# VectorE instead of ScalarE copies the first tile's transposed rows out of PSUM

**Profile.** How to read it: one execution, slowest core, us unless ns; L and a number is a source line. 1 busy time by engine, 2 the same in 40 slices (tenths; PEclk the granted TensorE clock), 3 DMA queues, 4 the chain that set the end, 5 groups by cost and what they waited for, 6 DMA issues and landing times.

```text
span 253.1 us, 4955 instructions
## 1 busy us (share of the span) xinstructions
PE 202.8 (80%) x952; PEld 99.0 (39%) x952; DVE 206.2 (81%) x250; ACT 205.7 (81%) x1826; POOL 186.2 (74%) x218
## 2 busy tenths in 40 slices
PE   0377877649768798979988699969864999999866
PEld 0223332223223354444433264435332454454555
DVE  0036999976999999997999889988966979998931
ACT  2026899994999999998989999998798598599921
POOL 5777777777777777777887788888886866899500
PEclk9999999976999999988999999999995899999968
DMA  4467999422221111111001200000100000000000
GB/s 104 127 174 214 323 367 319 101 42 48 43 44 27 31 27 28 26 30 26 16 3 21 30 16 16 17 18 18 19 18 8 1 0 1 3 1 0 0 3 0
DMA packets 10271, 14.61 MB, mean 58 GB/s; under 512 B 4209, under 2 KB 5601, under 8 KB 10242
## 3 DMA queue, kind: packets, MB, share of 16 engines
q1 hardware_dynamic: 6146, 10.10, 12.8%
q0 software_dynamic: 4096, 4.20, 8.4%
HBM read 14.28 MB, written 0.00 MB: 56 GB/s over the span
## 4 chain that ended last, share of the span: by engine, by line
POOL 30%; ACT 26%; PE 25%; issue 10%; DVE 6%; DMA 2%; DVEq 0%
POOL emb L399 23%; ACT product L630 22%; PE t_ps L501 15%; POOL product L411 7%; DVE product L589 4%; PE job_ps L472 2%; ACT product L633 2%; PE t_ps L543 1%; PE job_ps L455 1%; PE job_ps L436 1%; DVE pij L576 1%; DMA emb<-tbl,ids_sb 1%; PE job_ps L462 1%; ACT emb_t L619 1%; DMA ids_sb<-ids 1%
## 5 line engine op out<-in xcount | busy, mean ns | idle before, releaser
L630 ACT ACTIVATE product<-product 128x64 f32<-128x64 f32 x812 | 176.0, 450 | 10.6 <-DVE product L589 10.4
L589 DVE TENSOR_TENSOR product<-t_ps,emb 128x1024 f32<-128x1024 f32 (+4 forms) x156 | 154.5, 1022 | 31.4 <-PE t_ps L501 17.3
L630 ACT ACTIVATION_READ_ACCUMULATOR product<-product 128x1 f32 x812 | 168.8, 365 | 0.0
L501 PE MATMUL t_ps<-k_sb,emb_t 64*128 64x512 f32 (+5 forms) x624 | 149.9, 581 | 21.5 <-DVE product L589 17.8
L399 POOL DMA_INDIRECT emb<-tbl,ids_sb x128 | 121.4, 948 | 38.8 <-issue 36.0
L501 PEld LDWEIGHTS t_ps<-k_sb,emb_t 64*128 64x128 f32 x624 | 55.1, 198 | 70.7 <-issue 54.3
L411 POOL TENSOR_TENSOR product<-product 128x256 f32<-128x256 f32 (+5 forms) x84 | 64.1, 769 | 11.9 <-DVE product L589 7.1
L576 DVE TENSOR_REDUCE pij<-product 128x16 f32<-128x128 f32 (+5 forms) x86 | 61.5, 723 | 5.5 <-POOL product L411 5.5
L619 ACT COPY emb_t<-job_ps 128x128 f32<-128x128 f32 (+1 forms) x28 | 15.5, 554 | 20.4 <-PE job_ps L436 20.3
L436 PE MATMUL job_ps<-ident,emb 128*128 128x128 f32 x64 | 15.0, 330 | 18.0 <-DMA emb<-tbl,ids_sb 15.5
L633 ACT ACTIVATE product<-product 128x64 f32<-128x64 f32 x60 | 26.3, 443 | 2.6 <-DVE product L589 2.5
(11 more groups left out here) (42 smaller groups left out, 50.7 us busy)
## 6 DMA issues: line engine op xcount, KB each, us to landing
emb<-tbl,ids_sb POOLq DMA_INDIRECT x128, 2.5
k_sb<-k_cols SPq DMA_DIRECT2D x2, 496.0 KB, 5.5
k_sb<-k_cols SPq DMA_DIRECT2D x2, 464.0 KB, 5.2
k_sb<-k_cols SPq DMA_DIRECT2D x2, 432.0 KB, 3.6
k_sb<-k_cols SPq DMA_DIRECT2D x2, 400.0 KB, 4.6
k_sb<-k_cols SPq DMA_DIRECT2D x2, 368.0 KB, 4.6
k_sb<-k_cols SPq DMA_DIRECT2D x2, 336.0 KB, 3.2
k_sb<-k_cols SPq DMA_DIRECT2D x1, 608.0 KB, 5.3
```

Of the source, the lines that this page charges most:

```text
L501: done = pe.matmul(t_ps[g % T_BUFFERS][:, half, 0:width], rows[own, m, :], k_sb[own, at:at + width], start=True, stop=True)
L589: done = dve.tensor_tensor(product[g % PRODUCT_BUFFERS][:, 0:2 * width].rearrange("p (h x) -> p h x", h=2), t_ps[g % T_BUFFERS][:, :, 0:wi ...
L630: done = act.activation(terms, terms, ACT.Copy, accum_out=act_ps[:, at:at + 1])
```

**Starting point.**

| | before |
|---|---|
| median of 3 runs | 255.09 us (254.85 to 255.36) |
| the profiled execution, its time / its span | 254.95 us / 253.1 us |
| TensorE matmul busy | 202.8 us (80%) |
| VectorE busy | 206.2 us (81%) |
| ScalarE busy | 205.7 us (81%) |
| GpSimd busy | 186.2 us (74%) |
| the chain that ended last | GpSimd 30%, ScalarE 26%, TensorE 25%, issue 10%, VectorE 6% |
| mean granted clock of TensorE | 0.953 of full |

**Reference program.**

```python
e = jnp.stack([tbl_0[ids[:, 0]], ..., tbl_31[ids[:, 31]]], axis=1)      # 512 x 32 x 64
rows, cols = np.triu_indices(32, k=1)                                   # 496 pairs
p, q = e[:, rows, :], e[:, cols, :]
pij = jnp.einsum('bpe,dpe,bpd->bp', p, kernel, q)                       # 512 x 496
z = pij @ W.T + b                                                       # 512 x 256
h = jnp.concatenate([z, dense_ctx], axis=1)
h = jnp.maximum(h @ W_top1 + b_top1, 0.0)
h = jnp.maximum(h @ W_top2 + b_top2, 0.0)
y = h @ W_top3                                                          # 512 x 1
```

**Patch.** In the first tile the copy of each duo's turned rows out of job_ps goes from ScalarE (where it stood at the sums of the unit two earlier than the transposes' unit) to VectorE, where it stands ahead of the product of the unit at which TensorE turns the duo. Tiles 1 to 3 are as before.

```diff
@@ -241,7 +241,12 @@
 def act_jobs_at(g):
 
     after = [at for at in range(TOTAL) if max(at - JOB_LAG, 0) == g]
-    return [job for at in after for job in jobs_at(at) if signals(job)]
+    return [job for at in after for job in jobs_at(at) if signals(job) and not by_dve(job)]
+
+
+def by_dve(job):
+
+    return job[:2] == ("rows", 0)
 
@@ -583,6 +588,13 @@
                     dve.wait_ge(dve_summed, through(DVE_ORDER, g - PRODUCT_BUFFERS))
+                for job in jobs_at(g):
+                    if by_dve(job):
+                        group = job[2]
+                        per = DUOS // groups_of(0)
+                        dve.wait_ge(job_in_psum, job_number(job) + 1)
+                        dve.tensor_copy(emb_t[0][:, group * per:(group + 1) * per, :].rearrange("p m b -> p (m b)"),
+                                        job_ps[:, 0:per * ROWS]).then_inc(job_done, 1)
                 dve.wait_ge(t_ready, g + 1)
```

**Forecast.** GpSimd's gathers and sums were taken to bound the kernel, cutting earlier gains to about 0.54 us. With 0.2 us sure from ScalarE and part of the rest likely, 0.35 us came off 255.09 us: 254.75 us, range 254.1 to 255.6.

**Effect.** New time over old: 1.0094, so slower.

| | before | with the change |
|---|---|---|
| median, timed side by side | 254.56 us (253.50 to 255.36, 8 runs) | 257.09 us (254.85 to 258.30, 8 runs) |
| the profiled execution, its time / its span | 254.95 us / 253.1 us | 254.85 us / 253.0 us |
| VectorE busy | 206.2 us | 209.8 us |
| ScalarE busy | 205.7 us | 203.0 us |
| mean granted clock of TensorE | 0.953 | 0.966 |

The ratio of times is 1.0094, 95% interval 1.0055 to 1.0133: slower. The profiled execution is the shortest of the eight with the change, so its trace shows where the work stands, and not the whole loss; a second trace of the same kernel (256.49 us) follows with the experiments.

A forecast was written before the change was run, and what follows sets the result against it.

The forecast's parts named there:

- The idle 2.53 us swallows the seven copies: First tile, ahead of unit 27: the other seven copies add about 2.0 us on VectorE, within its 2.53 us of idle time.
- the fourteen copies leave ScalarE without moving the fence: First tile up to unit 27: the fence, set by a gather landing at 54.71 us, stays put when VectorE takes fourteen copies.
- The first seven fall where VectorE waits for gathers anyway: Early first tile: seven copies of about 0.28 us each fall into VectorE's waits for gathers, outside the added 2.0 us.
- Duo 14's copy falls into VectorE's next wait: First tile, after the first fourteen copies: VectorE makes this copy, estimated at about 0.28 us, while it waits anyway.
- 0.2 us from ScalarE for sure: Duo 15's copy, behind the first tile's fence: ScalarE, on the chain there, loses 0.20 us; VectorE gains 0.28 us.
- TensorE waits less and the clock may stay up: First tile, unit 27's matmuls, 2.08 us at a sunken clock: one to two microseconds come free if it doesn't sink.
- GpSimd cuts a gain to 0.54 us: GpSimd gathers without a gap until 122.8 us, then waits 0.54 us for VectorE at 130.66 us, which caps earlier gains.
- The tie of products and GpSimd at 146.94 us: At GpSimd's sums, begun right behind its last gather: products and GpSimd tie, so nothing takes up a VectorE delay.
- slow case: VectorE reaches unit 27 some 1 us later than 58.02 us, over 3.5 us added: 256.1 us; slower given 0.14.

**Why the prediction was wrong.**

The forecast was 254.75 us (254.1 to 255.6), about level with before; the kernel took 257.09 us against 254.56 us, 0.94% slower (0.55 to 1.33%).

The main cause: VectorE's copies make its product of unit 24 of the first tile some 2.4 us late, ScalarE's sums of that unit and its copy of tile 1's first turned rows behind them are late with it, and until this copy is done the one PSUM bank for transposes (job_ps) isn't free. TensorE, which works in order, waits for it, 2.31 and 1.62 us in two traces of the change, and with it unit 28. With that copy moved ahead of the sums, and all of VectorE's sixteen copies left where they are, the kernel took 254.25 us against 254.63 us of before (ratio 0.9995, 0.9973 to 1.0018): the loss is gone. The same move in the kernel before gave 254.15 us, so with it the sixteen copies cost 0.10 us, and without it 2.5 us.

Point by point:

- **"The idle 2.53 us swallows the seven copies": right for VectorE, and not enough.** The forecast took unit 27 of the first tile for a fence, since TensorE must turn the next tile's first rows there and these land late, and let the 2.53 us that VectorE idled ahead of it pay for the copies. It followed only VectorE to the fence. VectorE did start unit 27 at 57.86 us against 58.02 us. The step that failed is "the fourteen copies leave ScalarE without moving the fence": the fence of unit 27 stayed, but the next one, unit 28, hangs on ScalarE's copy, and ScalarE gets its work from VectorE. In a second trace of the changed kernel (256.49 us) ScalarE's 3.39 us of sums began at 54.53 us, the copy ended at 58.44 us, and product 28 moved from 60.44 to 61.70 us, 0.7 us of which goes with a lower granted clock (60.98 us in the first trace). Before, ScalarE had started those sums at 52.2 us and was done as the rows landed, so nothing in that profile showed as a wait.
- **"The first seven fall where VectorE waits for gathers anyway": wrong.** By unit 8, eight copies in, VectorE was 1.26 us late (29.18 against 27.92 us); the next six copies added 0.20 us each, so 1.26 + 1.2 = 2.46 us, and 2.45 us were measured at unit 25 (55.67 against 53.22 us). An engine that waits most of the time is still not free at the moment a transpose ends: TensorE's unit 2 waited 1.05 us for VectorE's copy, where it had waited 0.35 us for ScalarE's. With duos 0 to 6 alone on VectorE the kernel took 256.00 us against 255.04 us (1.0031, 1.0002 to 1.0060). That isn't the whole of it: with sixteen copies as mere extra work in the kernel before, and no wait moved, VectorE was 1.10 us late at unit 8 too, and the runs don't divide the 1.26 us. That the sum of 2.0 us was near was luck: it was 0 for the first seven copies and 2.0 us for the other seven, and measured 1.26 us up to the eighth and 1.2 us for the six behind it.
- **"Duo 14's copy falls into VectorE's next wait": right**, and of no use. The copy took 0.29 us of a longer wait; its transpose had to wait for the bank. With duos 14 and 15 left to ScalarE the kernel still took 256.73 us against 255.04 us (1.0079, 1.0045 to 1.0113).
- **"0.2 us from ScalarE for sure", for duo 15's copy, the only one behind the fence: not seen.** It went over to VectorE and stayed on the chain, with 0.21 us at 66.91 us where ScalarE's had 0.20 us at 65.09 us. In the same trace VectorE's delay grows from 0.54 us at unit 31 to 0.73 us at unit 32, right behind that copy; with duos 14 and 15 left to ScalarE it stays at 1.79 us.
- **"TensorE waits less and the clock may stay up": half right.** Unit 27's matmuls fell from 2.08 us to 1.13 us in one execution; the gain was lost in the wait for the bank that followed, and in a second execution the granted clock was at 0.50 (1.2 GHz) between 56 and 62 us all the same.
- **"GpSimd cuts a gain to 0.54 us": not refuted**, but it says nothing of a loss. GpSimd waits for VectorE ahead of 130.66 us already, and the gathers and sums behind that stand in its order, so a later product there makes it later by as much: in one trace a delay of 1.26 us at product 28 came out as 1.24 us at GpSimd's sums and 1.54 us in that execution's time (in the shortest execution of the change 0.54 us came out as 0.11 us). The tie of products and GpSimd at 146.94 us, which the forecast named for its slow case, isn't there: the sums that begin then take unit 9 of tile 2, whose product began at 142.38 us. And in that slow case VectorE had to reach unit 27 some 1 us late. In both traces of the change it reached it on time (57.86 and 57.73 us against 58.02 us); with ScalarE's copy of tile 1's first rows moved ahead of its sums it did come 1.03 us late (59.05 us), and the kernel lost nothing.

The Trainium skill, page "PSUM — Partial Sum Buffer", section "Engine vs sequencer instructions", states that the queues of ScalarE, VectorE and GpSimd are strictly first in, first out, and that matmuls start and complete in program order. The traces agree: in the profiled execution of the change VectorE was done with unit 28's buffer and operands before 57.1 us, and TensorE, idle until 58.71 us, did not pass the transpose that stood ahead of unit 28's matmuls.

What stays open: the same held bank shows in the trace of the kernel before with sixteen extra copies on VectorE, which loses 0.27% (-0.04 to 0.58%) and not 1%; and no execution near 258 us was profiled. The runs show that the loss goes through the held bank, and trace 1.3 us of the 2.5 us at product 28; in what way the longest executions lose the rest wasn't traced. The granted clock may have a part in it: of 13 executions with the change the two at a mean clock of 0.966 took 254.85 and 255.37 us, the others, at 0.946 to 0.959, at least 256.49 us. No run separates the clock from the wait for the bank.

**What to carry to other kernels.**

Before work is moved to an engine with idle time ahead of a fence, follow also what that engine feeds: an engine downstream that was done just in time has no wait in the profile, and becomes the wait. A shared buffer is held by whoever empties it last; put the copy that frees it ahead of long work that nobody waits for (here ahead of 3.4 us of sums), the more so where an in-order engine has other work behind the transpose. And a limit that caps a gain need not soften a loss.

**What the runs showed of the hardware.**

One VectorE copy of 128x128 float32 out of PSUM was recorded with 281 ns, but added only 0.20 us between its neighbours in a busy stretch, as the start times show (31.04 to 32.17 and 32.17 to 32.37 us): records overlap, and a sum of durations (4.5 us for sixteen) overstates the load.

Executions of one kernel differed by more than the first three times of before let expect: 253.03 to 256.28 us in 23 runs of before on one chip. The two traces of the change differ in the granted clock around the wait for the bank, 0.88 and 0.50 between 56 and 62 us, and by 0.7 us at product 28.

The Trainium skill, page "TensorE: Matmul & The Clock Gate", section "Part 1: The HAM clock gate (the "warmup" mystery)", says that a gate lets the clock through at half or at full rate, by how busy the engine has been. The rows agree as far as they go: 1.13 us for a unit's matmuls of 512 columns at the full granted clock (unit 27 with the change), and 2.08 us at 0.5 (the same unit before), where TensorE had idled 3.00 us ahead of it for a gather.
